# Two buffers for the experts' matrices, and an earlier place for their transfers

## The edit

The matrices and the second biases get two buffers, used in turn by round, with semaphores for each buffer. The issuing of the next round's matrices and second biases moves from EY to EX, where it stands behind the transfer of the same group's rows. The numbers of the experts are read from SBUF ahead of the wait at EX.

```diff
-    n.ew = n.sb("expert_w", [P, STEP_GROUPS * GROUP * (2 * D + 1)])
+    n.ew = n.sb("expert_w", [P, 2 * STEP_GROUPS * GROUP * (2 * D + 1)])
...
-        eb = n.sb("expert_b", [3, G3, GROUP, D], BF16, ctx=c)
+        eb = n.sb("expert_b", [3, 2, G3, GROUP, D], BF16, ctx=c)
...
+        def weight_buffer(r):
+
+            return (r - 1) % 2
+
+        def weights_loaded(r):
+
+            return 16 * GROUP * ((r + 1) // 2)
...
-                        elif what in ("EX", "EY") and k != EXPERT_STEPS[-1]:
-                            group = STEP_GROUPS * (k - EXPERT_STEPS[0] + 1) + arg
-                            if what == "EX":
-                                sp.wait_ge(misc_free, misc_index(k, pos) + 1)
-                                sp.dma_start(xs[:, arg], slot_rows(n.xs_dram, group)).then_inc(xs_loaded[arg], 16)
-                            else:
-                                experts = tile_experts(group * GROUP)
-                                sp.wait_ge(misc_free, misc_index(k, pos) + 1)
-                                load_weights(arg, experts)
+                        elif what == "EX" and k != EXPERT_STEPS[-1]:
+                            group = STEP_GROUPS * expert_round(k) + arg
+                            experts = tile_experts(group * GROUP)
+                            sp.wait_ge(misc_free, misc_index(k, pos) + 1)
+                            sp.dma_start(xs[:, arg], slot_rows(n.xs_dram, group)).then_inc(xs_loaded[arg], 16)
+                            load_weights(expert_round(k) + 1, arg, experts)
...
                         elif what == "EH":
-                            pe.wait_ge(w_loaded[arg], 16 * GROUP * expert_round(k))
+                            r = expert_round(k)
+                            pe.wait_ge(w_loaded[weight_buffer(r)][arg], weights_loaded(r))
...
                         elif what == "EY":
-                            pe.wait_ge(b_loaded[arg], 16 * GROUP * expert_round(k))
+                            r = expert_round(k)
+                            pe.wait_ge(b_loaded[weight_buffer(r)][arg], weights_loaded(r))
```

More of the change, by code:

```diff
@@ L988, in attention @@
         wsz = 2 * D + 1
-        ew = n.ew[:].rearrange("p (e t w) -> p e t w", e=G3, t=GROUP)
+        ew = n.ew[:].rearrange("p (s e t w) -> p s e t w", s=2, e=G3, t=GROUP)
         x0 = G3 * GROUP * ROW
@@ L1021, in attention @@
         xs_loaded = [n.sem(f"slots_loaded{e}", c) for e in range(G3)]
-        w_loaded = [n.sem(f"expert_loaded{e}", c) for e in range(G3)]
-        b_loaded = [n.sem(f"second_biases_loaded{e}", c) for e in range(G3)]
+        w_loaded = [[n.sem(f"expert_loaded{s}_{e}", c) for e in range(G3)] for s in range(2)]
+        b_loaded = [[n.sem(f"second_biases_loaded{s}_{e}", c) for e in range(G3)] for s in range(2)]
         last_h_scaled = n.sem("last_h_scaled", c)
@@ L1063, in tile_experts, with load_weights @@
                             for t in range(GROUP)]
-                def load_weights(e, experts):
+                def load_weights(r, e, experts):
+                    s = weight_buffer(r)
                     for t, x in enumerate(experts):
-                        sp.dma_start(ew[:, e, t, :], I["expert_w"][bass.ds(x, 1)].rearrange("o d h -> d (o h)")
-                                     ).then_inc(w_loaded[e], 16)
+                        sp.dma_start(ew[:, s, e, t, :], I["expert_w"][bass.ds(x, 1)].rearrange("o d h -> d (o h)")
+                                     ).then_inc(w_loaded[s][e], 16)
                     for t, x in enumerate(experts):
-                        sp.dma_start(eb[:, e, t, :], n.b2_dram[bass.ds(x, 1)].rearrange("o s d -> (o s) d")
-                                     ).then_inc(b_loaded[e], 16)
+                        sp.dma_start(eb[:, s, e, t, :], n.b2_dram[bass.ds(x, 1)].rearrange("o s d -> (o s) d")
+                                     ).then_inc(b_loaded[s][e], 16)
                 def slot_rows(dram, group):
@@ L1132, in step @@
                         e = WEIGHT_STEPS.index(k)
-                        load_weights(e, tile_experts(e * GROUP))
+                        load_weights(1, e, tile_experts(e * GROUP))
                     if k == EXPERT_STEPS[0] - 1:
@@ L1253, in step @@
                         elif what == "EH":
-                            pe.wait_ge(w_loaded[arg], 16 * GROUP * expert_round(k))
+                            r = expert_round(k)
+                            pe.wait_ge(w_loaded[weight_buffer(r)][arg], weights_loaded(r))
                             for i in range(GROUP):
-                                m = pe.matmul(psM[:, i * P:(i + 1) * P], ew[:, arg, i, 0:D], xT[:, arg, i * P:(i + 1) * P],
+                                m = pe.matmul(psM[:, i * P:(i + 1) * P], ew[:, weight_buffer(r), arg, i, 0:D], xT[:, arg, i * P:(i + 1) * P],
                                               start=True, stop=True)
@@ L1259, in step @@
                         elif what == "EY":
-                            pe.wait_ge(b_loaded[arg], 16 * GROUP * expert_round(k))
-                            pe.matmul(psM[:], n.ones_b[0:3], eb[:, arg].rearrange("s t d -> s (t d)"), start=True, stop=False,
+                            r = expert_round(k)
+                            pe.wait_ge(b_loaded[weight_buffer(r)][arg], weights_loaded(r))
+                            pe.matmul(psM[:], n.ones_b[0:3], eb[:, weight_buffer(r), arg].rearrange("s t d -> s (t d)"), start=True, stop=False,
                                       skip_group_check=True)
@@ L1264, in step @@
                             for i in range(GROUP):
-                                m = pe.matmul(psM[:, i * D:(i + 1) * D], hT[:, arg, i * P:(i + 1) * P], ew[:, arg, i, D:2 * D],
+                                m = pe.matmul(psM[:, i * D:(i + 1) * D], hT[:, arg, i * P:(i + 1) * P],
+                                              ew[:, weight_buffer(r), arg, i, D:2 * D],
                                               start=False, stop=True, skip_group_check=True)
@@ L1604, in step @@
                                               psM[:].rearrange("p (i t) -> p i t", i=GROUP),
-                                              ew[:, arg, :, 2 * D:2 * D + 1].broadcast_to([P, GROUP, P]), ALU.add
+                                              ew[:, weight_buffer(expert_round(k)), arg, :, 2 * D:2 * D + 1].broadcast_to([P, GROUP, P]), ALU.add
                                               ).then_inc(misc_free, 1)
```

## The program it belongs to

```python
scores = softmax(xf @ Wg)
top_w, top_idx = top_k(scores, 2)
top_w = softmax(top_w)
combine = sum(one_hot(top_idx, 32) * top_w[..., None], axis=1)
hdn = gelu(einsum('td,edh->eth', xf, W1) + b1[:, None, :], approximate=False)
y_e = einsum('eth,ehd->etd', hdn, W2) + b2[:, None, :]
y = einsum('etd,te->td', y_e, combine)
# x = x + attention(layernorm(x)) + y
```

## Baseline

| what | value |
|---|---|
| median of 3 runs | 1051.57 us (1050.44 to 1058.06) |
| span of the profiled execution | 1048.8 us |
| TensorE matmul busy | 870.2 us, 83% |
| VectorE busy | 796.6 us, 76% |
| ScalarE busy | 668.8 us, 64% |
| GpSimd busy | 380.9 us, 36% |
| mean granted TensorE clock | 0.953 |
| expert_w transfers | 96 of 128.5 KB |

### One profiled run, no edit

The page is one execution under the profiler, slowest core; times in us unless marked ns, Lnnn a source line. Parts: engine busy times, 40 slices in busy tenths (PEclk is TensorE's granted clock), DMA queues, the critical chain, the costliest instruction groups (busy, mean ns, idle before and its releaser), DMA issues.

```text
span 1048.8 us, 31662 instructions
## 1 busy us (share of the span) xinstructions
PE 870.2 (83%) x13149; PEld 437.8 (42%) x13151; DVE 796.6 (76%) x1237; ACT 668.8 (64%) x1054; POOL 380.9 (36%) x515
## 2 busy tenths in 40 slices
PE   1677777799898888886788799997989899899986
PEld 1355553344444444442343233333544444454432
DVE  7997987677788788778897879796576775776734
ACT  3234331676666666563477589886788588678795
POOL 3433324215235143152314066771524434343220
PEclk9899995999999999998899799999899999999998
DMA  6900034464153262341414125362455455454054
GB/s 167 259 21 21 21 96 91 93 133 114 51 127 88 60 143 63 85 118 36 116 38 113 37 73 158 96 162 63 123 158 132 120 142 133 135 147 120 21 149 118
DMA packets 116020, 108.55 MB, mean 104 GB/s; under 512 B 14706, under 2 KB 108836, under 8 KB 115492
## 3 DMA queue, kind: packets, MB, share of 16 engines
q1 hardware_dynamic: 108772, 94.95, 35.5%
q0 software_dynamic: 7104, 11.57, 4.2%
HBM read 64.73 MB, written 48.35 MB: 108 GB/s over the span
## 4 chain that ended last, share of the span: by engine, by line
PE 48%; DVE 17%; ACT 15%; issue 9%; SPq 6%; DMA 3%; POOL 2%; ACTq 0%; DVEq 0%
PE a_psO L1321 13%; DVE a_maxes L1549 7%; ACT a_Pt L1407 6%; PE a_psS L1300 6%; PE a_psS L1280 6%; ACT a_Pt L1403 3%; PE a_psM L1256 2%; PE a_psS L1162 2%; PE a_psM L1345 2%; PE a_psM L1189 2%; PE a_psM L1265 2%; SPq L1044 2%; PE f_ps_d L823 2%; PE f_ps_g L801 1%; SPq L1062 1%
## 5 line engine op out<-in xcount | busy, mean ns | idle before, releaser
L1549 DVE TENSOR_REDUCE a_maxes<-a_psS 128x2 f32<-128x1024 f32 (+3 forms) x432 | 505.3, 1182 | 152.7 <-PE a_psS L1162 149.2
L1407 ACT ACTIVATE a_Pt<-a_psS,alpha 128x512 f32<-128x512 f32 x512 | 316.7, 694 | 79.7 <-PE a_psS L1162 78.2
L1321 PE MATMUL a_psO<-a_Pt,V 128*32 128x256 f32 (+3 forms) x3072 | 259.5, 418 | 7.8 <-ACT a_Ob L1412 3.5
L1280 PE MATMUL a_psS<-K,Q 60*64 60x512 bf16 (+3 forms) x2048 | 177.2, 360 | 52.0 <-ACT a_Pt L1403 22.4
L1403 ACT ACTIVATE a_Pt<-a_psS 128x1024 f32<-128x1024 f32 (+1 forms) x176 | 162.7, 943 | 59.9 <-PE a_psS L1162 58.2
L1300 PE MATMUL a_psS<-Q,K 63*64 63x512 bf16 (+3 forms) x2048 | 178.8, 363 | 13.5 <-DVE a_maxes L1549 8.9
L1300 PEld LDWEIGHTS a_psS<-Q,K 63*64 63x64 bf16 x2048 | 57.9, 105 | 142.1 <-issue 81.5
L1280 PEld LDWEIGHTS a_psS<-K,Q 60*64 60x64 bf16 x2048 | 60.6, 110 | 125.0 <-ACT a_Pt L1403 34.1
L1162 PE MATMUL a_psS<-dist,eye 64*64 64x64 bf16 x2048 | 104.5, 194 | 0.0
L1670 POOL DMA_INDIRECT y<-spare,r_sent_id x64 | 61.4, 959 | 115.1 <-PE a_psS L1162 106.7
L1321 PEld LDWEIGHTS a_psO<-a_Pt,V 128*32 128x32 f32 x3072 | 64.0, 109 | 90.2 <-issue 65.0
(11 more groups left out here) (245 smaller groups left out, 1265.7 us busy)
## 6 DMA issues: line engine op xcount, KB each, us to landing
stack<-parts SPq DMA_DIRECT2D x192, 128.0 KB
expert_w<-in_expert_w SPq DMA_DIRECT2D x96, 128.5 KB
Q<-stack SPq DMA_DIRECT2D x64, 192.0 KB
K<-stack SPq DMA_DIRECT2D x64, 192.0 KB
xs<-in_c_no_token SPq DMA_DIRECT2D x24, 258.0 KB, 5.9
slots_flat<-xs SPq DMA_DIRECT2D x24, 258.0 KB, 4.0
xnT<-xnT_dram SPq DMA_DIRECT2D x16, 256.0 KB, 3.2
slots_flat<-y SPq DMA_DIRECT2D x16, 256.0 KB, 4.6
```

The source lines that it names most:

```text
L1280: pe.matmul(banks[HEAD_ROWS * hf:HEAD_ROWS * (hf + 1), b, x * w:(x + 1) * w], Q[rows, k % 4, q, at:at + HEAD_ROWS], K[rows, k % 4, q, 0:w] ...
L1321: m = pe.matmul(psO[32 * j:32 * (j + 1), q0 + part * wp:q0 + (part + 1) * wp], V[:, (src - 2) // 2 % 2, kt, r, j, :], Pt[:, (nB.at(src) + ...
L1407: m = act.activation(Pt[:, u % RING, b, :], scores[:, b, :], ACT.Exp, bias=0.0, scale=n.alpha[:, h:h + 1])
L1549: dve.tensor_reduce(maxes[:, k % 2, i, :, heads[0] // 2:heads[0] // 2 + pairs], src, AX, ALU.max, negate=True).then_inc(a_free, 1)
```

## On the chip

Run time stayed within half a per cent, down by 0.41%.

| kernel | median | lowest to highest | runs |
|---|---|---|---|
| before | 1057.13 us | 1050.44 to 1139.48 | 20 |
| changed | 1050.40 us | 1045.49 to 1059.49 | 20 |

The ratio of the changed kernel to the one before is 0.9959 (95% interval 0.9941 to 0.9977): 0.41% faster, about 4.3 us of 1057 (2.4 to 6.2). It leaves out disturbed runs, such as that of 1139.48 us, and is not the quotient of the medians. The runs of one kernel differ by more than that, so a single profile cannot show the gain by its span: the profiled execution of the changed kernel had a span of 1049.7 us, the one before 1048.8.

The account below looks back on a forecast made before the run. TensorE leads the expert steps, some of them held by SyncE's late issuing of expert matrices. The terms 5.7 + 2 + 1 - 2, about 6.5 us, took 1051.6 to about 1045 us, range 1039 to 1051.

Parts of the forecast that it names:

- The first term: Expert steps: TensorE's three waits for expert matrices go, saving 5.7 us in all, 3.0 at most.
- The second term: EH behind the longest wait ran 1.89 us against 1.16; 0.7 us each time, about 2 us saved in three.
- The third term: Of TensorE's five waits for VectorE's maxima, 6.4 us, 1 us goes, as disturbance behind a stall.
- The fourth: 2 us taken back from the saving, since an engine freed of one wait meets others.
- The other side: Earlier issuing delays Q and K stack writes or row transfers: about 13 us more, 1064 us; slower by over 1%: 0.06.

## Review

### Why the prediction was right in its cause and missed the time

**The cause was right and is shown.** The prediction held that TensorE waited because SyncE's queue came late to the next round's expert matrices. In the step with the longest wait the change issues the last group's matrices 32 us ahead of the multiplication that reads them instead of 4.5, and TensorE's waits for matrices went from 5.7 us to none. The result is 0.41% faster, ratio 0.9959 (0.9941 to 0.9977). With the two buffers kept and the issuing put back to its late place, the waits were 4.7 us and the ratio 0.9996 (0.9968 to 1.0024). With one buffer and only the reading of the expert numbers moved ahead, which shortens the late block of issuing by 2.4 us a group, the waits were gone and the ratio was 0.9944 (0.9915 to 0.9973). So the time at which the queue issues is the main cause, and the second buffer matters only as what allows a much earlier issue.

The Trainium skill, on the page DMA: Bandwidth & Descriptors, section Issuing engines are not separate DMA queues, says that issuing from several engines only saves the sequencer's time to start a transfer, "which is usually small relative to the DMA itself". For one transfer the trace agrees: four matrices took 1.92 us to issue, about 0.5 us each, and a matrix landed 2.7 us after its issue (median, changed kernel). In a row it was not small here: four reads and eight transfers took 6.4 us of one queue, and the group that stood last came too late.

**The step that put the time off is the start of the sum.** The prediction took about 6.5 us from 1051.57 us, the median of three runs that themselves spread over 7.6 us (1050.44 to 1058.06), more than the gain it forecast. Over 20 runs the kernel before has 1057.13 us, 5.6 us more, and the changed one 1050.40, 5.4 us above the 1045 predicted. From 1057.13 the same 6.5 us would have led to 1050.6. That this comes so near is luck: the ratio of the runs gives 4.3 us (2.4 to 6.2), less than the sum, and a later timing of the same two kernels gave more, ratio 0.9916 (0.9888 to 0.9944), 5.9 to 11.9 us. The terms of the sum add up to 6.7, and three of the four were not what they were taken for.

**The first term, 5.7 us of direct waits, was nearly right.** At an equal amount of time at half clock the first seven of the eight expert steps were 4.2 and 4.7 us shorter with the change, a little less than the waits. Of the three waits one was only 0.5 us; the two long ones, 3.0 and 2.2 us, are the gain.

**The second term, 2 us for slower multiplications behind the waits, was wrong in its working.** The prediction saw the first-matrix multiplication (EH) behind the longest wait take 1.89 us against 1.16 and charged the difference of 0.7 us to all three waits. The two others in the same trace of the kernel before were not slower:

```profile
905.84 1.13 PE L1256 MATMUL a_psM<-slots_flat,expert_w 128*128 128x128 f32 x8 [0.50 <-DMA expert_w<-in_expert_w]
910.34 1.13 PE L1256 MATMUL a_psM<-slots_flat,expert_w 128*128 128x128 f32 x8 [2.18 <-DMA expert_w<-in_expert_w]
```

What slowed the one was TensorE's clock, which fell to 1.2 GHz right behind that wait (0.53 in the 3.5 us after it). In a second profile of the same kernel the same wait, 3.0 us, was followed by full clock (1.00). Without any such wait TensorE still spent between 3.4 and 20.5 us of the expert steps at half clock in four profiles, each time behind idle time around gelu, and the steps took 247.3 to 254.4 us: 0.42 us for each microsecond at half clock. Of the six long waits in the three profiles that have them, four were followed by 3.4 us at half clock, so such a wait brought about 1.4 us more or nothing. That is why the expert steps of the first pair of profiles differ by 8.7 us, more than the waits. In the mean the term may be near its size: 40 runs of the kernel before against 26 of the changed one put 1.4 us down to the clock, but that is not clear of their scatter. The Trainium skill's page TensorE: Matmul & The Clock Gate, section Part 1: The HAM clock gate, describes the half rate as the default that activity releases. The trace agrees as far as every drop named here stands behind idle time of TensorE; idle time of the same length brought one in some executions and none in others.

**The third term, 1 us less waiting for VectorE's maxima, had the wrong sign.** These waits were partly put down to the disturbance behind a stall. Both rows of them together went from 7.0 us (6.4 and 0.6) to 8.0 (6.7 and 1.3) with the change, and from 7.7 to 8.0 in the second pair of profiles. The five larger ones took 6.7 us in the six other profiles, with and without waits for matrices; they belong to the order of the work.

**The fourth, 2 us taken back for other waits, was too large.** TensorE's idle time in those seven steps fell by 4.7 us (25.7 to 21.0) and 5.1 us (26.2 to 21.1) in the two pairs of profiles, where 5.7 and 5.6 us of waits for matrices went. So 0.5 to 1.0 us came back, most of it as the waits for VectorE's maxima just named. No other wait grew into a large one: the second largest row of the changed kernel, 3.2 us for ScalarE's projection parts, was there before with the same 3.2.

**The other side did not come.** The Q and K stack writes, feared to be held up by the earlier block of issuing, start 26.0 us behind the first turning of rows (EX) in their step, with and without the change.

### What to carry to other kernels

When a consumer waits for a transfer, look at when the queue issued it and at what stood ahead of it in that queue; register reads and issues of other transfers count there too. A second buffer helps only if the wait for the reader ended last; here hoisting the reads did the same with one buffer. Where the clock of TensorE moves between executions, compare stages at equal time at half clock, and take the size of a gain under 1%, and the time that a forecast starts from, from many timed runs on both sides. Before a price seen behind one wait is charged to all of them, look at the others in the same trace.

### What was not expected of the hardware

Four reads of numbers from SBUF into SyncE's registers cost its queue 2.4 us, against 3.6 us for issuing the eight transfers that use them (1.95 and 1.60 in one group). One and the same program spent 3.4 us of its expert steps at half clock in one execution and 13.7 in another, and reached its first expert step at 723.1 us in the one and at 712.0 in the other.
